# GpSimd multiplies both halves of a state by C in one 1024-column operation

## The chip, the cores and the metric

The kernel runs on one core of a Trainium2 chip. The core has five engines that run side by side and meet only at semaphores: TensorE (PE, matrix products into the memory PSUM), VectorE (DVE), ScalarE (ACT), GpSimd (POOL, which works on SBUF only) and SyncE (SP, which issues most transfers). Each engine takes its instructions strictly in the order in which they are written. The metric is the device time of one execution in microseconds (us), median of the runs.

## The reference, cut to what matters

The network has four layers of three blocks each, on 128 sequences of 64 tokens with 128 features. The change lies in the first block of the second layer, a selective state-space block. Cut down, it computes

```python
proj = einsum('bld,od->blo', x, W_in)
x_s, z, B_s, C_s, dt = split(proj)            # 256, 256, 16, 16, 8 wide
x_s = silu(conv4(x_s) + conv_b)
dt  = softplus(dt @ W_dt.T + b_dt)
A   = -exp(A_log)                             # 256 channels x 16 states
def step(h, inp):                             # over the 64 tokens
    dA = exp(dt_t[..., None] * A)
    h = dA * h + dt_t[..., None] * b_t[:, None, :] * u_t[..., None]
    y = einsum('bdn,bn->bd', h, c_t)          # sum over the 16 states
out = residual + ((y + x_s * D) * silu(z)) @ W_out.T, then a layer norm
```

What matters here: for each of the 16 states n, the scanned h is multiplied by C_n and added into y.

## The kernel before

The 8192 tokens are worked on in 16 groups of 512 (8 sequences). Channels lie on the 128 partitions and the 512 tokens of a group in the columns, so the 256 channels are two halves of 128x512. For a group there are 16 states and 32 steps; step s is half s % 2 of state n = s // 2. Groups 1 to 14 run in one hardware loop; group 0 and group 15 are written out apart. The order of the instructions on each engine is written out by hand, and every wait is a semaphore that counts up.

One step, in the names of the code (line numbers are those of the profile):

- PE copies row B_n over the partitions into PSUM (spread_b, L1480) and row C_n likewise (spread_c, L1487). There are two PSUM banks for B and only one for C.
- ACT copies C_n from PSUM to SBUF (L1035, tile wk(18 + n % 2)) and computes the decay exp(dt*A) of a step into PSUM (decay, L1026).
- DVE computes dt*u*B (product, L2174) and then the scan over the tokens (L2186), which writes h to wk(14 + h), one buffer for each half.
- POOL multiplies h by C_n (L674) into wk(16 + s % 2), one operation of 512 columns for each step.
- PE adds the product into one of two PSUM banks for y by multiplying it with the identity (L1522); each half is two instructions of the trace. These two are called Y(n) below.

The order on PE in state n is: C(n+1), B(n+2), the part start(n) of the next group, the wait for hc_ready of half 0, Y of half 0, the wait for half 1, Y of half 1. C(n+1) waits until ACT has copied C(n), and ACT's order is: copy C(n), decay of step 2n+1, decay of step 2n+2, then its own part start(n).

The next group's preparation is cut into slots, one for each state, and woven into all engines as start(slot). Slot 1 scales the tokens on DVE (L1777), slot 3 makes B and C (PE L1452, ACT L976, DVE L2091), slots 4 and 5 the convolution (8 matmul instructions each, PE L1460, then ACT L984), slots 6 and 7 the product for z (PE L1578, ACT L989), slot 8 and slots 9 and 10 the time step dt (PE L1468, ACT L993; PE L1473, DVE L2099). ACT's part of a slot waits for PE's part of the same slot and stands in ACT's queue before the copy C(n+1) and the decay of step 2n+3. At the end of a group hand_over runs on ACT (L1004 to L1013) and on DVE (L2112, L2115), and DVE then reads both y banks (L2202). The closing norm of the previous group (residual, L2126 to L2154) is woven into slots 0 to 8 on DVE. POOL also computes one small reciprocal root for each of the two norms (L635 after step 1, L666 after step 6).

Of the kernel before, what the change touches and what calls it, by code (L numbers as in the profile page):

```python
# [18 lines left out]
ALU = mybir.AluOpType  # L19
# [75 lines left out]
def per_group():  # L95

    units = {ph: a["units"] for ph, a in ATT.items()}
    pairs = {ph: 2 * n for ph, n in units.items()}
    tiles = {ph: m["tiles"] for ph, m in MOE.items()}
    every_phase = {ph: 1 for ph in range(12)}  # L100
    every = {ph: 1 for ph in range(12) if ph not in SPARSE}
    steps = {L1A: 2 * D_STATE}
    states = {L1A: D_STATE}
    return {
        "x_updated": every_phase, "var_ready": every, "rstd_ready": every,
        "xn_ready": every, "xnt_psum": every, "xnt_ready": every,
        "ctx_landed": {L0X: 16, L1X: 16, L2X: 16, L3X: 16}, "ctx_values_landed": {L1X: 32, L2X: 16},
        "ctx_psum": {L0X: 2, L1X: 1, L2X: 1}, "ctxt_ready": {L0X: 2, L1X: 1, L2X: 1},
        "row_landed": {L0X: 48, L1X: 32, L3X: 16}, "row_used": {L1X: 1, L3X: 1},
        "proj_psum": {L0A: 4, L0X: 4, L1A: 8, L2A: 3, L2X: 4, L3A: 4},  # L110
        "qt_ready": {ph: 1 for ph in ATT}, "kt_ready": {ph: 1 for ph in ATT if ph != L1X},
        "v_held": {L0A: 2, L0X: 2, L2X: 2, L3A: 2}, "v_ready": {**{ph: 1 for ph in ATT}, L2A: 1},
        "kbd_ready": {ph: 1 for ph in ATT},
        "scores_psum": pairs, "scores_read": pairs, "masked": {L0X: 8, L1X: 8}, "exp_ready": units,
        "summed": units, "rsum_ready": units, "probs_ready": units, "probst_psum": units, "probst_ready": units,
        "heads_psum": units, "ht_ready": {ph: 1 for ph in ATT}, "out_psum": every,
        "xn_kept": {L0X: 1}, "xn_moved_on": {L0X: 1}, "xnt_held": {ph: 1 for ph in MOE}, "cwt_held": {ph: 1 for ph in MOE},
        "logits_psum": {ph: 1 for ph in MOE}, "logits_shifted": {ph: 1 for ph in MOE},
        "logits_exp": {ph: 1 for ph in MOE},
        "cw_ready": {ph: 1 for ph in MOE}, "cwt_psum": {ph: 1 for ph in MOE}, "cwt_ready": {ph: 1 for ph in MOE},  # L120
        "gate_psum": tiles, "up_psum": tiles, "silu_ready": tiles, "h_ready": tiles, "down_done": tiles,
        "wbc_psum": tiles, "wbc_read": tiles,
        "yt_ready": {**{ph: 1 for ph in MOE}},
        **{name: {L1A: 1} for name in (
            "res_var_ready", "res_rstd_ready", "bc_high", "bc_rest", "bc_middle", "bc_held", "bc_ready", "held_moved",
            "dt_raw", "dt_soft", "xn_moved", "res_ready", "res_stats", "res_aggr", "res_scaled", "res_gained", "res_shifted")},
        "xs_raw": {L1A: 2}, "z_raw": {L1A: 2}, "dth_read": {L1A: 1}, "u_ready": {L1A: 1}, "zs_ready": {L1A: 1},
        "dtr_ready": {L1A: 1}, "soft_exp": {L1A: 1}, "soft_ready": {L1A: 1}, "dt_ready": {L1A: 1},
        "b_psum": states, "c_psum": states, "c_ready": states, "db_ready": steps,
        "da_ready": steps, "scan_ready": steps, "hc_ready": steps, "hc_used": steps,  # L130
        "ym_psum": {L1A: 1}, "ym_ready": {L1A: 1},
        "qk_shifted": {L2A: 2}, "qk_exp": {L2A: 2}, "qkt_psum": {L2A: 1}, "qkt_ready": {L2A: 1},
        "kv_psum": {L2A: 1}, "kv_ready": {L2A: 1}, "den_psum": {L2A: 1}, "y_ready": {L2A: 1},
        "dep_psum": {L3X: 1}, "dep_ready": {L3X: 1}, "u_scaled": {L3X: 1},
    }
# [63 lines left out]
def decoder(nc, d, out_dram, counts):  # L199
    ctx = ExitStack()  # L200
    with ctx:
# [55 lines left out]
        def wk(k, n=1):  # L257
            return work[:, k * 512:(k + n) * 512]
# [81 lines left out]
        bc_rest = soft_e[0:NBC, 0:512]  # L340
        bc_mid = soft_d[0:NBC, 0:256].bitcast(BF16)
        dtr = soft_r[0:8, 0:512]

        TURN = {L0A: OB, L3A: OB, L0X: banks[:, 7, :], L1X: banks[:, 7, :], L2X: OB}
        HEADS = NB
# [292 lines left out]
        def _(eng):  # L638
# [9 lines left out]
            def woven(ph, i, front):  # L648
# [12 lines left out]
                if ph == L1A:  # L661
                    late = late_of(ph, i)

                    def residual_rstd(at):
                        eng.wait_ge(*at("res_var_ready"))
                        eng.tensor_tensor(res_rstd[:, :], res_var[:, :], power[:, :], ALU.pow)\  # L666
                            .then_inc(S["res_rstd_ready"].sem, 1)

                    for s in range(2 * D_STATE):
                        eng.wait_ge(*at("scan_ready", s + 1))  # L670
                        eng.wait_ge(*at("c_ready", s // 2 + 1))
                        if s >= 2:
                            eng.wait_ge(*at("hc_used", s - 1))
                        eng.tensor_tensor(wk(16 + s % 2), wk(14 + s % 2), wk(18 + s // 2 % 2), ALU.mult)\  # L674
                            .then_inc(S["hc_ready"].sem, 1)
                        if s == 1 and front:
                            pool_rstd(front.at, eng, 1)
                        if s == 6 and late:
                            residual_rstd(late)
                    if not front:  # L680
                        residual_rstd(at)
                    return
# [44 lines left out]
        def _(eng):  # L727
# [235 lines left out]
            def mamba(ph, i, front):  # L963
# [67 lines left out]
                for n in range(D_STATE):  # L1031
                    eng.wait_ge(*at("c_psum", n + 1))
                    if n >= 2:
                        eng.wait_ge(*at("hc_ready", 2 * n - 2))
                    eng.activation(wk(18 + n % 2), banks[:, MAMBA_C, :], ACT.Copy)\  # L1035
                        .then_inc(S["c_ready"].sem, 1)
                    decay(2 * n + 1)
# [64 lines left out]
        def _(eng):  # L1102
# [333 lines left out]
            def mamba(ph, i, front):  # L1436
# [75 lines left out]
                for n in range(D_STATE):  # L1512
                    if n + 1 < D_STATE:
                        spread_c(n + 1, at)
                    if n + 2 < D_STATE:
                        spread_b(n + 2, at)
                    if front:
                        start(n)
                    for h in range(2):

                        eng.wait_ge(*at("hc_ready", 2 * n + h + 1))
                        ins = mm(banks[:, MAMBA_Y + h, :], ident, wk(16 + h), start=n == 0, stop=n == D_STATE - 1)  # L1522
                        ins.then_inc(S["hc_used"].sem, 1)
                if front:
                    first_spreads()
                else:
# [172 lines left out]
        def _(eng):  # L1699
# [380 lines left out]
            def mamba(ph, i, front):  # L2080
# [97 lines left out]
                for s in range(2 * D_STATE):  # L2178
# [2 lines left out]
                        product(s + 1)  # L2181
                    eng.wait_ge(*at("db_ready", s + 1))
                    eng.wait_ge(*at("da_ready", s + 1))
                    if s >= 2:
                        eng.wait_ge(*at("hc_ready", s - 1))
                    eng.tensor_tensor_scan(wk(14 + h), banks[:, MAMBA_DECAY + h, :], db[s % 3], 0.0,  # L2186
                                           ALU.mult, ALU.add).then_inc(S["scan_ready"].sem, 1)
                    if h == 1:
                        if late:
# [6 lines left out]
                            start(st)  # L2196
                if front:
                    hand_over()
                eng.wait_ge(*at("hc_used", 2 * D_STATE))
                eng.wait_ge(*at("held_moved"))  # L2200
                for h in range(2):
                    ins = STT(wk(12 + h), wk(4 + h), col(f"l1_d{h}"), banks[:, MAMBA_Y + h, :], ALU.mult, ALU.add)  # L2202
# [364 lines left out]
```

## Time and profile before

| | us |
|---|---|
| median of 3 runs (lowest to highest) | 7620.98 (7619.99 to 7622.12) |
| the profiled execution | 7623.55 |
| its span in the profile | 7621.7 |
| the state-space stage in the span | about 2045 to 3325 |

A line of the profile's first part gives an engine, its busy time, its share of the span and the number of its instructions. The span is the time from the first to the last instruction of the profiled execution; the profiled execution's own time is 1.85 us more. In a timeline a row is: start, duration, engine, line, operation, output<-input, shape, count, and in brackets the idle time of that engine just before and what ended it. Busy shares are means over stages with different limits, so the stage that is changed must be read by itself.

### The profile page before, as it was taken

What the parts mean: (1) busy time and instruction counts of PE and PEld (TensorE: products, weight loads), DVE (VectorE), ACT (ScalarE), POOL (GpSimd) and SP (SyncE); (2) the same over time, 40 slices, a digit from 0 to 9 for tenths busy, and PEclk for the clock granted to TensorE, in tenths of its full rate; (3) what the DMA queues carried; (4) which work ended last, traced back from release to release, by engine and by line L of the source; (5) the groups of instructions that cost most, each with busy time, mean ns of one, the idle gap of its engine ahead of it and who ended that gap; (6) DMA issues with size and microseconds to landing.
All of it is one profiled execution on the core that took longest, in us unless ns stands there. A gap on an engine that the chain in (4) does not pass through costs nothing.

```text
span 7621.7 us, 101014 instructions
## 1 busy us (share of the span) xinstructions
PE 5371.3 (70%) x32744; PEld 2924.6 (38%) x32744; DVE 4592.5 (60%) x9829; ACT 2710.1 (36%) x4311; POOL 2030.7 (27%) x1592
## 2 busy tenths in 40 slices
PE   3676666399377777755677777777799977665690
PEld 2444444255122222223333754444444434443240
DVE  4655455233499999987655666767566656665232
ACT  1433332133255555543332124444333334411230
POOL 1221111512455555532100002323100012212406
PEclk9887776699698989975688778888899978866895
DMA  4000000112000000011000000000000000020122
GB/s 152 0 0 19 24 25 10 56 55 64 25 0 0 0 0 0 0 26 35 18 0 0 0 7 9 11 8 10 2 0 0 0 28 0 0 66 15 61 76 70
DMA packets 196819, 166.10 MB, mean 22 GB/s; under 512 B 33018, under 2 KB 181323, under 8 KB 195925
## 3 DMA queue, kind: packets, MB, share of 16 engines
q1 hardware_dynamic: 180308, 130.92, 5.8%
q0 software_dynamic: 16384, 33.59, 1.6%
q8 instruction: 68, 1.11, 0.1%
q14 instruction: 59, 0.48, 0.0%
HBM read 122.47 MB, written 52.46 MB: 23 GB/s over the span
## 4 chain that ended last, share of the span: by engine, by line
issue 45%; PE 25%; POOL 13%; DVE 12%; DMA 2%; ACT 2%; DVEq 0%; POOLq 0%; SPq 0%; ACTq 0%
POOL work L629 4%; DVE work L2186 4%; PE banks L1673 3%; PE banks L1662 3%; PE banks L1665 3%; PE banks L1380 3%; PE banks L1365 3%; POOL moe_x L706 2%; PE banks L1347 2%; PE banks L1108 2%; POOL work L674 2%; PE banks L1460 1%; PE banks L1522 1%; POOL sel L629 1%; POOL work L718 1%
## 5 line engine op out<-in xcount | busy, mean ns | idle before, releaser
L674 POOL TENSOR_TENSOR work<-work 128x512 f32<-128x512 f32 x512 | 713.1, 1394 | 557.3 <-DVE work L2186 495.0
L1522 PE MATMUL banks<-work,squares 128*128 128x512 f32 x1024 | 632.2, 712 | 252.6 <-POOL work L674 250.8
L1859 DVE TENSOR_REDUCE att_small<-banks 128x8 f32<-128x512 f32 (+1 forms) x512 | 347.4, 679 | 467.5 <-PE banks L1204 467.5
L2398 DVE TENSOR_TENSOR sel<-sel,banks 128x512 f32<-128x512 f32 (+1 forms) x320 | 193.7, 606 | 701.1 <-PE banks L1665 665.6
L635 POOL TENSOR_TENSOR rstd<-vare,power 128x4 f32<-128x4 f32 x144 | 145.1, 1008 | 1693.7 <-DVE vare L1772 1689.1
L629 POOL TENSOR_TENSOR work<-work,att_small 128x1024 f32<-128x1024 f32 (+1 forms) x224 | 344.1, 1536 | 935.1 <-DVE att_small L1873 935.1
L820 ACT ACTIVATE work<-banks 128x1024 f32<-128x1024 f32 (+1 forms) x320 | 273.2, 854 | 711.9 <-PE banks L1216 711.5
L1026 ACT ACTIVATE banks<-work,l1w 128x512 f32<-128x512 f32 x512 | 350.7, 689 | 379.7 <-DVE work L2186 376.6
L1216 PE MATMUL banks<-squares,work 128*128 128x128 f32 x1408 | 260.3, 336 | 290.5 <-POOL work L629 290.3
L2186 DVE TENSOR_TENSOR_SCAN work<-banks,work 128x512 f32<-128x512 f32 x336 | 407.6, 1213 | 46.9 <-issue 46.1
L1522 PEld LDWEIGHTS banks<-work,squares 128*128 128x128 f32 x1024 | 175.8, 207 | 639.3 <-POOL work L674 609.0
L718 POOL DMA_INDIRECT work<-moe_y,rt x256 | 242.8, 948 | 663.0 <-DMA moe_y<-work 445.9
L2003 DVE TENSOR_TENSOR work<-work,banks 128x512 f32<-128x512 f32 (+1 forms) x304 | 208.5, 686 | 299.5 <-ACT work L900 290.6
L629 POOL TENSOR_TENSOR sel<-sel,att_small 128x1024 f32<-128x1024 f32 (+1 forms) x96 | 154.9, 1614 | 872.3 <-DVE att_small L1873 872.3
L1108 PE MATMUL banks<-squares,work 128*128 128x128 f32 x960 | 194.0, 334 | 271.7 <-DMA work<-moe_x 161.7
L1204 PE MATMUL banks<-work 32*64 32x256 f32 (+1 forms) x4096 | 306.6, 413 | 84.9 <-DVE work L1861 82.9
L1216 PEld LDWEIGHTS banks<-squares,work 128*128 128x128 f32 x1408 | 197.0, 170 | 423.6 <-POOL work L629 374.0
L1365 PE MATMUL banks<-xnt,small 128*128 128x512 f32 (+1 forms) x608 | 345.2, 651 | 10.7 <-ACT work L891 10.7
L900 ACT ACTIVATE work<-banks 128x512 f32<-128x512 f32 (+1 forms) x304 | 181.4, 597 | 462.4 <-PE banks L1365 462.0
L1347 PE MATMUL banks<-work,small 128*128 128x512 f32 (+1 forms) x608 | 323.0, 613 | 14.5 <-DVE work L2008 14.5
L1380 PE MATMUL banks<-xnt,small 128*128 128x512 f32 (+1 forms) x608 | 328.1, 621 | 0.0
L1216 PE MATMUL banks<-squares,sel 128*128 128x128 f32 x640 | 159.1, 424 | 237.0 <-POOL sel L629 236.3
(357 smaller groups left out, 12377.4 us busy)
## 6 DMA issues: line engine op xcount, KB each, us to landing
work<-in_ctx SPq DMA_DIRECT2D x32, 512.0 KB, 3.8
work<-moe_x SPq DMA_DIRECT2D x64, 256.0 KB, 2.9
moe_y<-work SPq DMA_DIRECT2D x64, 256.0 KB, 2.3
moe_x<-in_zeros SPq DMA_DIRECT2D x16, 640.0 KB, 39.4
sel<-in_ctx SPq DMA_DIRECT2D x32, 256.0 KB, 4.0
big<-in_ffn_l SPq DMA_DIRECT2D x1, 6144.0 KB, 21.1
big<-in_ffn_l SPq DMA_DIRECT2D x1, 5168.0 KB, 15.1
work<-in_mask_f SPq DMA_DIRECT2D x16, 256.0 KB, 3.1
```

The costliest lines, as they stand in the source:

```text
L629: eng.tensor_tensor(e, e, over(att_small[:, 2 + u % 2, 0:a.n // a.keys], a.keys), ALU.mult)\
L674: eng.tensor_tensor(wk(16 + s % 2), wk(14 + s % 2), wk(18 + s // 2 % 2), ALU.mult)\
L718: eng.indirect_dma_start(tokens_all[:, t, :], None, d["moe_y"][0:REGIONS * CAP // (2 if half else 1), :], bass.IndirectOffsetOnAxis(get_fr ...
L1026: eng.activation(banks[:, MAMBA_DECAY + h, :], wk(8 + h), ACT.Exp, scale=l1w[:, h, 4 + n:5 + n])\
L1108: ins = eng.transpose(dst[:, t * P:(t + 1) * P], src, ident)
L1216: ins = eng.transpose(probs_bank[:, j * P:(j + 1) * P], a.sc[u % 4][:, j * P:(j + 1) * P], ident)
L1347: mm(banks[:, 7, :], wd[0:r, f, :], wk(3 + f % 2)[0:r], start=f == 0, stop=f == tiles - 1).then_inc(S["down_done"].sem, 1)
L1365: mm(banks[0:r, 2 + f % 2, :], wg[:, f * P:f * P + r], xnt[:, :], start=True, stop=True)\
L1380: mm(banks[0:r, 4 + f % 2, :], wu[:, f * P:f * P + r], up_in, start=True, stop=True)\
L1522: ins = mm(banks[:, MAMBA_Y + h, :], ident, wk(16 + h), start=n == 0, stop=n == D_STATE - 1)
L1859: link(eng.tensor_reduce(mh, raw, AXX, ALU.max))
L2186: eng.tensor_tensor_scan(wk(14 + h), banks[:, MAMBA_DECAY + h, :], db[s % 3], 0.0, ALU.mult, ALU.add).then_inc(S["scan_ready"].sem, 1)
```

## The change

POOL now does one operation for each state, on both halves: 1024 columns, h of the two halves times C_n read twice. The scanned states and the products get two buffers each of two halves, alternating by state: wk(14, 2) and a part of big for h, wk(16, 2) and another part of big for the product. The semaphores hc_ready and hc_used count states and no longer steps. PE waits once in a state, for both halves, and then issues all of Y(n). The scans of state n wait for the product of state n-2. POOL's two small operations keep their places among the states (after state 0 and after state 3). Nothing is changed in what DVE, ACT and PE compute.

```diff
-        "da_ready": steps, "scan_ready": steps, "hc_ready": steps, "hc_used": steps,
+        "da_ready": steps, "scan_ready": steps, "hc_ready": states, "hc_used": states,
...
+        state_h = (wk(14, 2), big[:, 2, 0:1024])
+        state_hc = (wk(16, 2), big[:, 1, 0:1024])
...  GpSimd
-                    for s in range(2 * D_STATE):
-                        eng.wait_ge(*at("scan_ready", s + 1))
-                        eng.wait_ge(*at("c_ready", s // 2 + 1))
-                        if s >= 2:
-                            eng.wait_ge(*at("hc_used", s - 1))
-                        eng.tensor_tensor(wk(16 + s % 2), wk(14 + s % 2), wk(18 + s // 2 % 2), ALU.mult)\
-                            .then_inc(S["hc_ready"].sem, 1)
-                        if s == 1 and front:
+                    halves = lambda ap: ap.rearrange("p (h n) -> p h n", h=2)
+                    for n in range(D_STATE):
+                        eng.wait_ge(*at("scan_ready", 2 * n + 2))
+                        eng.wait_ge(*at("c_ready", n + 1))
+                        if n >= 2:
+                            eng.wait_ge(*at("hc_used", n - 1))
+                        eng.tensor_tensor(halves(state_hc[n % 2]), halves(state_h[n % 2]), times(wk(18 + n % 2), 2),
+                                          ALU.mult).then_inc(S["hc_ready"].sem, 1)
+                        if n == 0 and front:
                             pool_rstd(front.at, eng, 1)
-                        if s == 6 and late:
+                        if n == 3 and late:
                             residual_rstd(late)
...  ScalarE
                     if n >= 2:
-                        eng.wait_ge(*at("hc_ready", 2 * n - 2))
+                        eng.wait_ge(*at("hc_ready", n - 1))
                     eng.activation(wk(18 + n % 2), banks[:, MAMBA_C, :], ACT.Copy)\
...  TensorE
+                    eng.wait_ge(*at("hc_ready", n + 1))
                     for h in range(2):
-
-                        eng.wait_ge(*at("hc_ready", 2 * n + h + 1))
-                        ins = mm(banks[:, MAMBA_Y + h, :], ident, wk(16 + h), start=n == 0, stop=n == D_STATE - 1)
-                        ins.then_inc(S["hc_used"].sem, 1)
+                        ins = mm(banks[:, MAMBA_Y + h, :], ident, state_hc[n % 2][:, h * 512:(h + 1) * 512],
+                                 start=n == 0, stop=n == D_STATE - 1)
+                    ins.then_inc(S["hc_used"].sem, 1)
...  VectorE
-                    if s >= 2:
-                        eng.wait_ge(*at("hc_ready", s - 1))
-                    eng.tensor_tensor_scan(wk(14 + h), banks[:, MAMBA_DECAY + h, :], db[s % 3], 0.0,
+                    if st >= 2:
+                        eng.wait_ge(*at("hc_ready", st - 1))
+                    eng.tensor_tensor_scan(state_h[st % 2][:, h * 512:(h + 1) * 512], banks[:, MAMBA_DECAY + h, :], db[s % 3], 0.0,
                                            ALU.mult, ALU.add).then_inc(S["scan_ready"].sem, 1)
...
-                eng.wait_ge(*at("hc_used", 2 * D_STATE))
+                eng.wait_ge(*at("hc_used", D_STATE))
```

`times(ap, 2)` reads the same 512 columns twice, by a second dimension of stride zero.

## Rows read from the trace of the kernel before

**Rows 1.** First part of the page: engine, busy us (share of the span) xinstructions.
```profile
PE 5371.3 (70%) x32744; PEld 2924.6 (38%) x32744; DVE 4592.5 (60%) x9829; ACT 2710.1 (36%) x4311; POOL 2030.7 (27%) x1592
```
**Rows 2.** Windows, one group: length, busy us (instructions) by engine, clock, DMA.
```profile
2204.00:2283.00 79.00, 61.33 (x146) 21.52 (x144) 74.48 (x109) 45.55 (x68) 45.93 (x34) 0.93 0.00 0
```
**Rows 3.** Groups of instructions by shape, POOL: busy us, mean ns | idle before, releasers.
```profile
L674 POOL TENSOR_TENSOR work<-work 128x512 f32<-128x512 f32 x512 | 713.1, 1394 | 557.3 <-DVE work L2186 495.0 <-ACT work L1035 53.8 <-PE banks L1522 8.1
L629 POOL TENSOR_TENSOR work<-work,att_small 128x1024 f32<-128x1024 f32 x128 | 243.4, 1901 | 454.4 <-DVE att_small L1873 454.4
L629 POOL TENSOR_TENSOR work<-work,att_small 128x512 f32<-128x512 f32 x96 | 100.7, 1049 | 480.8 <-DVE att_small L1873 480.8
```
**Rows 4.** Timeline of group 2, slots 3 to 5, from step 7 on.
```profile
2219.52 1.21 DVE L2186 TENSOR_TENSOR_SCAN work<-banks,work 128x512 f32<-128x512 f32 x1
...
2221.44 1.26 POOL L674 TENSOR_TENSOR work<-work 128x512 f32<-128x512 f32 x1
...
2222.76 1.12 PE L1522 MATMUL banks<-work,squares 128*128 128x512 f32 x2 [1.07 <-POOL work L674]
...
2223.72 0.38 PE L1487 MATMUL banks<-rt,pick 96*128 96x512 bf16 x1
...
2229.68 1.22 DVE L2186 TENSOR_TENSOR_SCAN work<-banks,work 128x512 f32<-128x512 f32 x1 [2.63 <-issue]
...
2233.18 1.88 PE L1522 MATMUL banks<-work,squares 128*128 128x512 f32 x4
...
2234.89 0.38 PE L1487 MATMUL banks<-rt,pick 96*128 96x512 bf16 x1
```
**Rows 5.** Timeline of the same group, slot 7.
```profile
2241.36 0.60 ACT L989 ACTIVATE big<-banks 128x512 f32<-128x512 f32 x1 [1.18 <-PE banks L1578]
...
2242.33 0.70 ACT L1026 ACTIVATE banks<-work,l1w 128x512 f32<-128x512 f32 x1
...
2243.98 1.21 DVE L2186 TENSOR_TENSOR_SCAN work<-banks,work 128x512 f32<-128x512 f32 x1
```
**Rows 6.** Timeline of the same group, slots 8 and 9.
```profile
2245.27 1.64 POOL L674 TENSOR_TENSOR work<-work 128x512 f32<-128x512 f32 x1 [0.31 <-DVE work L2186]
...
2246.97 1.13 PE L1522 MATMUL banks<-work,squares 128*128 128x512 f32 x2 [0.46 <-POOL work L674]
...
2248.45 1.12 PE L1473 MATMUL banks<-sel,wdt 8*128 8x512 f32 x2
...
2249.61 0.75 DVE L2099 TENSOR_SCALAR work<-banks,cols 128x512 f32<-128x512 f32 x1 [0.40 <-PE banks L1473]
```
**Rows 7.** Timeline of the same group, from C(15) to the hand-over.
```profile
2268.75 0.38 PE L1487 MATMUL banks<-rt,pick 96*128 96x512 bf16 x1
...
2269.16 0.60 ACT L1035 ACTIVATE work<-banks 128x512 f32<-128x512 f32 x1
...
2270.84 0.61 ACT L1004 ACTIVATE rt<-rt 96x512 bf16<-96x512 bf16 x1
...
2276.59 1.32 DVE L2115 TENSOR_TENSOR work<-work,big 128x1024 f32<-128x1024 f32 x1 [0.88 <-ACT big L1010]
```
**Rows 8.** Timeline of VectorE, last group: scans four steps apart, and the end.
```profile
3292.50 1.21 DVE L2186 TENSOR_TENSOR_SCAN work<-banks,work 128x512 f32<-128x512 f32 x1
...
3299.35 1.21 DVE L2186 TENSOR_TENSOR_SCAN work<-banks,work 128x512 f32<-128x512 f32 x1
...
3312.47 1.19 DVE L2186 TENSOR_TENSOR_SCAN work<-banks,work 128x512 f32<-128x512 f32 x1
3316.33 1.40 DVE L2202 SCALAR_TENSOR_TENSOR work<-work,cols,banks 128x512 f32<-128x512 f32 x2 [2.67 <-PE banks L1522]
```
**Rows 9.** Timeline, the same DVE operation beside POOL's products and without them; then POOL beside DVE.
```profile
2230.82 2.05 DVE L2142 TENSOR_SCALAR xnt<-xnt,res_mv,res_rstd 128x128 f32<-128x128 f32 x4
...
3324.47 1.11 DVE L2142 TENSOR_SCALAR xnt<-xnt,res_mv,res_rstd 128x128 f32<-128x128 f32 x4 [1.12 <-POOL res_rstd L666]
...
2265.57 2.16 POOL L674 TENSOR_TENSOR work<-work 128x512 f32<-128x512 f32 x1 [0.31 <-DVE work L2186]
```
**Rows 10.** Timeline of PE: one half of Y in slot 1, at the lower clock.
```profile
2211.66 2.08 PE L1522 MATMUL banks<-work,squares 128*128 128x512 f32 x2 [0.54 <-POOL work L674]
```

## The prediction

> **What bounds the kernel now.** I read the page first, then the changed stage by windows, then POOL's groups by shape, then one group's timeline. Over the whole span no engine is full: PE 70%, DVE 60%, POOL 27% [rows 1]. Those are means over twelve stages. In the stage that is changed, one group of 79.0 us has DVE busy for 74.5 us, PE 61.3, POOL 45.9 and ACT 45.6 [rows 2]. So DVE, with its products and scans, sets the pace here, and it stands still for 4.5 us of a group. The timeline names the largest parts: 2.63 us at step 11 [rows 4], 0.40 us before L2099 of slot 9 [rows 6] and 0.88 us before L2115 in the hand-over [rows 7]. None of them is a wait for POOL. POOL itself waits mostly for the scans, 495.0 of 557.3 us [rows 3]: it is late by design and idle in between. What the change saves on POOL is therefore worth nothing by itself. What counts is the moment at which PE gets a state's product, because PE works in order and everything it has to supply next stands behind Y(n).
>
> **One operation of 1024 columns.** The trace has none with two full inputs. Nearest: 128x512 of this line, most of them near 1.27 us (1.26 in the first POOL row of [rows 4]; the mean is 1.39 us, stretched beside DVE work) [rows 3, 4]. L629, with a small second input, takes 1.049 us for 512 and 1.901 us for 1024 columns, 0.85 us for 512 more and 0.20 us fixed [rows 3]. With the same 0.20 fixed, 1.27 becomes 2 x 1.07 + 0.20 = 2.34; scaling by 1.901/1.049 gives 2.30. I take 2.35. The lower bound is the 1.90 of L629, the upper bound twice 1.27 = 2.54.
>
> **When Y comes (the main term).** Call E the end of a state's second scan. Before, POOL started half 1 at about E + 0.1 and PE had half 0 already added, so after POOL's 1.27 us only one half was left. After it PE spreads C 0.96 us behind the start of that half (2222.76 to 2223.72). Now both halves finish 2.35 us after E + 0.1, and four matmul instructions run instead of two: four start C 1.71 us behind their start where nothing was waited for (2233.18 to 2234.89), that is 0.43 us for one, so 0.86 us for the two more [rows 4]. So everything PE issues after Y(n), C(n+2), B(n+3) and start(n+1), comes later by D = (T - 1.27) + 0.86 = T - 0.41 = 1.94 us for T = 2.35.
>
> **Where 1.94 us is covered and where not.** In a state without extra DVE work the path is E, 0.1, POOL 2.35, 0.05, Y and C 1.82, 0.41 to ACT's copy of C, 0.59 for it, 0.70 for the decay of the fourth step on, 0.05: 6.1 us [rows 4, 5, 7]. DVE reaches that scan by itself 3299.35 - 3293.71 = 5.64 us after E [rows 8]. So 0.45 us is missing in two states; the slots' DVE work covers it, of which any two neighbouring slots of a middle group have at least one operation, such as L2099's 0.75 us [rows 6]. What is not covered are the paths that go through start(n+1) and the one at the end:
> - Slot 5, step 11. DVE already waits 2.63 us. ACT stands in slot 4 until PE has done the convolution, which stands behind Y(3). Before, POOL took step 7 at 2221.44 although its scan ended at 2219.52 + 1.21 = 2220.73, because L666 lay between [rows 4]. Now L666 comes after the operation, so it starts 0.61 us earlier and the shift is 1.94 - 0.61 = 1.33 us. All of it adds to the wait. (In slot 3 DVE's L2091 waits for PE too, up to 1.94 us; that stall lies ahead of this one and is swallowed by it.)
> - Slot 7, step 17. z passes PE, ACT L989, the copy of C(8), then the decay, done at 2242.33 + 0.70 = 2243.03; the scan starts at 2243.98 [rows 5]. Spare 0.95, so 1.94 - 0.95 = 0.99 us is lost.
> - Slot 9. L2099 follows PE's dt product directly and waits already (0.40 us) [rows 6]. Behind Y(8) it is 1.94 us later, all lost.
> - Hand-over. C(15) at 2268.75 + 1.94 = 2270.69; copy 0.41 later, 0.59 + 0.69 for copy and last decay, so L1004 starts at 2272.38, not 2270.84. DVE's L2115 waits for the end of this ACT chain already [rows 7]: 1.54 us lost. Y(15) ends at about the same moment, so it adds nothing more.
>
> Sum of a group: 1.33 + 0.99 + 1.94 + 1.54 = 5.8 us. Group 0 has no residual work on DVE and is not looser; I count it as the others: 15 x 5.8 = 87.0 us. The last group has no next group: three times 0.45 = 1.35 us in its states 9 to 15, and at its end DVE waits 2.67 us for PE [rows 8], which grows by 1.08 (POOL) + 0.86 (half 0 of Y) = 1.94. Together 3.3 us.
>
> **What is moved or added at no cost.** The second buffers let a scan wait for the product of state n-2 whole; it is done 2.45 us after E and the scan comes more than 3.4 us after E. Behind that scan stand only DVE's own instructions. Without this cover it would cost DVE the difference. ACT's copy C(n) waits for the same product, but C(n) itself comes later, behind Y(n-2). L635 starts at most 1.08 us later, behind state 0's operation, and DVE's L1777 reads it only after two more scans, 3.4 us. Fewer waits and 16 fewer POOL operations a group (16 x 0.20 = 3.2 us of POOL time) lie beside DVE: nothing. The rest of the network is untouched.
>
> **Sum.** 87.0 + 3.3 = 90.3 us on the profiled 7623.55 (span 7621.7 and 1.85 around it) gives 7713.9; the median of the runs lies 2.6 lower than the profiled execution, so 7711. With T = 1.90, D is 1.49 and a group loses 0.88 + 0.54 + 1.49 + 1.09 = 4.0: 60 + 2.5 = 63, time 7684. With T = 2.54, D is 2.13 and the group's sum 6.56: 98 + 4 = 102, time 7723.
>
> **The rivals.**
> 1. PE falls to its lower level of clock. The stage has 0.93 of full speed now [rows 2]; one half of Y took 2.08 us at the lower level against 1.12 [rows 10, 4], so four instructions cost some 1.7 us more, and all of them now lie on the path. If longer gaps before Y put two of the four places at the lower clock, 3.4 us a group more: 15 x 3.4 = 51, time 7762. For: PE will wait in one long piece. Against: its work in a state stays, and slots 4 to 11 keep it loaded. "TensorE: Matmul & The Clock Gate" of the Trainium skill (Part 1) says that the gate follows how busy PE has recently been, which is this rival's mechanism. Chance 0.14.
> 2. Faster: DVE's own operations get shorter. L2142 takes 2.05 us beside POOL's products and 1.11 without them [rows 9]. If POOL's single operation missed L2142 and L1777, which has the same form, 2 x 0.94 = 1.9 us a group would come back, 15 x 1.9 = 28 us: 7593 if the four places cost nothing. It decides from where their sum, 4T - 3.6, falls under 1.9, at T = 1.38; the lower bound is 1.90, and the operation starts right at E, where those DVE operations start too. The "GPSIMD Engine Reference" of the Trainium skill (section 1) says that the SBUF interface is shared, with contention for DVE operations in a two-port mode or with two SBUF inputs; the trace agrees, 2.05 against 1.11 us. Chance 0.06.
> 3. No change: the slack I read from one group is not typical, or Y x4 overlaps with the wait more than I think; 7616 to 7630. For: DVE's own load is unchanged. Against: slots 5, 9 and the hand-over have DVE waiting on exactly this path already. Chance 0.08.
> 4. The operation is slower than two: reading C twice or standing beside DVE work (a 512 took 2.16 us beside L2106 [rows 9]) makes T 3.3 in most states. Four places x 0.95 x 15 = 57 more: 7768. Chance 0.07.
>
> **How the numbers follow.** The forecast has 0.65, with a range of its own of 7684 to 7735. Only changes above 0.2%, 15 us, can be told from none. Slower: 0.65 + 0.14 + 0.07 = 0.86; same 0.08; faster 0.06. The range 7650 to 7765 leaves out rivals 2 and 3 (0.14) and about half of 4 and a little of 1.
>
> **What would show it.** L674 has 256 operations of 128x1024 of about 2.35 us. A group is near 85 us with DVE still busy some 74.5. The wait at step 11 is near 4.0 us, L2099 of slot 9 waits near 2.3, L2115 near 2.4, and a new wait of about 1 us stands before step 17; C(n+2) comes about 4.3 us after E. I am wrong if DVE's waits stay while the time rises (then DVE's operations grew), if T is near 1.9, or if the granted clock of the stage falls clearly below 0.93.

## The result, and the profile after

The change makes the kernel slower: 7880.9 us median (7874.0 to 7882.8, 4 runs) against 7620.5, a ratio of 1.034 with a 95% interval of 1.0327 to 1.0353. That is 260 us where 90 were forecast. The direction was right, the size was not, and the time lies outside the range. The spans of the two profiled executions, 7621.7 and 7872.2 us, differ by 250.5.

First the changed operation itself, by shape as in [rows 3] (busy us, mean ns | idle before, releasers):

```profile
L677 POOL TENSOR_TENSOR work<-work 128x1024 f32<-128x1024 f32 x128 | 322.4, 2519 | 616.1 <-DVE work L2189 525.4 <-ACT work L1038 73.1 <-PE banks L1524 17.5
L677 POOL TENSOR_TENSOR big<-big,work 128x1024 f32<-128x1024 f32 x128 | 315.9, 2468 | 270.7 <-DVE big L2189 251.6 <-PE banks L1524 19.1
```

The view of line L677 gives its shortest and median instance:

```profile
L677 POOL TENSOR_TENSOR work<-work x128: 2338/2352/3246, 2047.0 to 3554.2; 128x1024 f32<-128x1024 f32 x128
```

POOL did what it was meant to do: 638.3 us in 256 operations instead of 713.1 in 512, one of them 2.35 us in the median and up to 3.2. None of the 75 us came back in the time.

Now the 14 middle groups as one window each, before and after: length, busy us (instructions) of PE, PEld, DVE, ACT, POOL, granted clock, DMA. These two rows are [rows 2] taken over all 14 groups.

```profile
2119.60:3252.50 1132.90, 880.08 (x2016) 312.47 (x2016) 1056.98 (x1541) 650.81 (x967) 655.33 (x476) 0.90 0.00 0
```
```profile
2134.20:3489.20 1355.00, 952.15 (x2016) 369.74 (x2016) 1130.85 (x1541) 645.25 (x967) 586.94 (x252) 0.81 0.00 0
```

Divided by 14: a group grew from 80.9 to 96.8 us, by 15.9. DVE's busy time grew by 5.3 us, from 75.5 to 80.8, with the same 1541 instructions, and its standstill by 10.6 us, from 5.4 to 16.0. The clock granted to TensorE fell from 0.90 to 0.81 of full speed, that is, more of the stage at 1.2 GHz instead of 2.4. The last group, to the end of its L2204 (now L2207), grew by 9.2 us (66.4 to 75.6) and the first by some 14.5. Two things were in the result that the sum did not have: DVE's own instructions became longer, and PE ran more at its lower clock.

Where DVE stands still is read from its groups by shape over the 14 middle groups (busy us, mean ns | idle before, releasers). The scans of even states write to work and those of odd states to big; step 11 belongs to state 5 and step 17 to state 8. After the change:

```profile
L2102 DVE TENSOR_SCALAR work<-banks,cols 128x512 f32<-128x512 f32 x28 | 20.8, 742 | 62.0 <-PE banks L1476 62.0
L2094 DVE TENSOR_TENSOR big<-banks,rt 96x512 f32<-96x512 f32 x14 | 9.6, 687 | 29.2 <-ACT rt L979 29.2
L2177 DVE TENSOR_TENSOR work<-work,banks 128x512 f32<-128x512 f32 x294 | 197.4, 671 | 19.4 <-PE banks L1483 18.0
L2189 DVE TENSOR_TENSOR_SCAN work<-banks,work 128x512 f32<-128x512 f32 x154 | 187.4, 1217 | 31.7 <-ACT banks L1029 31.0
L2189 DVE TENSOR_TENSOR_SCAN big<-banks,work 128x512 f32<-128x512 f32 x140 | 170.3, 1216 | 34.1 <-ACT banks L1029 16.3 <-issue 15.2 <-DVE sel L2177 2.4
L2115 DVE TENSOR_TENSOR work<-work,sel 128x1024 f32<-128x1024 f32 x14 | 30.2, 2160 | 20.8 <-ACT sel L1009 20.8
L2118 DVE TENSOR_TENSOR work<-work,big 128x1024 f32<-128x1024 f32 x14 | 17.2, 1225 | 7.0 <-ACT big L1013 6.5
L2141 DVE TENSOR_SCALAR res_var<-res_mv 128x4 f32<-128x4 f32 x14 | 19.2, 1373 | 0.5
L2145 DVE TENSOR_SCALAR xnt<-xnt,res_mv,res_rstd 128x128 f32<-128x128 f32 x56 | 45.4, 872 | 0.0
L1780 DVE TENSOR_SCALAR rt<-xs,mv,rstd 128x128 f32 x56 | 40.9, 790 | 1.8
L1775 DVE TENSOR_SCALAR vare<-mv 128x4 f32<-128x4 f32 x14 | 10.2, 727 | 0.5
```

and before:

```profile
L2099 DVE TENSOR_SCALAR work<-banks,cols 128x512 f32<-128x512 f32 x28 | 20.6, 737 | 5.5 <-PE banks L1473 5.5
L2186 DVE TENSOR_TENSOR_SCAN work<-banks,work 128x512 f32<-128x512 f32 x294 | 356.7, 1213 | 45.0 <-issue 45.0
L2112 DVE TENSOR_TENSOR work<-work,sel 128x1024 f32<-128x1024 f32 x14 | 20.5, 1462 | 0.8 <-ACT sel L1006 0.8
L2115 DVE TENSOR_TENSOR work<-work,big 128x1024 f32<-128x1024 f32 x14 | 18.2, 1301 | 14.3 <-ACT big L1010 14.3
L2138 DVE TENSOR_SCALAR res_var<-res_mv 128x4 f32<-128x4 f32 x14 | 2.4, 170 | 0.5
L2142 DVE TENSOR_SCALAR xnt<-xnt,res_mv,res_rstd 128x128 f32<-128x128 f32 x56 | 28.6, 571 | 0.0
L1777 DVE TENSOR_SCALAR rt<-xs,mv,rstd 128x128 f32 x56 | 25.9, 520 | 1.8
L1772 DVE TENSOR_SCALAR vare<-mv 128x4 f32<-128x4 f32 x14 | 2.4, 169 | 0.5
```

Behind the second bar stands the idle time: the dt product's reader (slot 9) waits 62.0 us in 14 groups instead of 5.5, L2094 of slot 3 and the products behind B have joined it, and the scans wait 65.8 us instead of 45.0; all of these hang on what PE supplies behind Y. The hand-over (L2115 and L2118, before L2112 and L2115) grew less, from 15.1 to 27.8 us. In front of the bar stands the mean: the operation on four columns, L2141, takes 1373 ns instead of 170, which cannot be its own work. Not every DVE operation is longer: the scans, which also read PSUM, keep theirs (1217 and 1216 ns against 1213).

The timeline of one group, slot 2, shows both causes at once:

```profile
2250.11 2.34 POOL L677 TENSOR_TENSOR work<-work 128x1024 f32<-128x1024 f32 x1 [4.51 <-ACT work L1038]
...
2251.11 1.37 DVE L2141 TENSOR_SCALAR res_var<-res_mv 128x4 f32<-128x4 f32 x1
...
2252.51 3.78 PE L1524 MATMUL banks<-work,squares 128*128 128x512 f32 x4 [4.00 <-POOL work L677]
...
2256.08 0.63 PE L1490 MATMUL banks<-rt,pick 96*128 96x512 bf16 x1
```

L2141 ends at 2252.48, and POOL's operation at 2252.45: the small instruction stood until POOL was done. Its line is much the same in all middle groups, 1372 ns in the median and 1378 at most. And Y's four instructions take 3.78 us, so C comes 3.57 us behind their start and not the 1.82 of the sum; PE had stood for 4.00 us ahead of them. The windows of this group show the clock: 0.69 in slots 1 to 3, 1.00 in slots 4 and 5, where the convolutions fill PE, and 0.78 from 2290 to 2310 us, slots 9 to 12.

```profile
2239.60:2258.50 18.90, 13.45 (x24) 4.89 (x24) 16.11 (x28) 5.92 (x9) 8.09 (x6) 0.69 0.00 0
2258.50:2274.00 15.50, 13.98 (x35) 6.08 (x36) 14.05 (x18) 8.22 (x14) 5.63 (x3) 1.00 0.00 0
...
2290.00:2310.00 20.00, 14.28 (x27) 4.73 (x25) 14.48 (x18) 8.91 (x14) 9.42 (x4) 0.78 0.00 0
```

Over the 14 groups Y is slow in the even states (products in work) and less so in the odd ones (products in big). After the change, and before:

```profile
L1524 PE MATMUL banks<-work,squares 128*128 128x512 f32 x448 | 345.3, 915 | 283.3 <-POOL work L677 283.3
L1524 PE MATMUL banks<-big,squares 128*128 128x512 f32 x448 | 255.8, 699 | 78.6 <-POOL big L677 78.4
```
```profile
L1522 PE MATMUL banks<-work,squares 128*128 128x512 f32 x896 | 558.2, 718 | 222.5 <-POOL work L674 221.6
```

Slot 9 of the same group, the place of [rows 6]:

```profile
2288.64 3.68 PE L1524 MATMUL banks<-work,squares 128*128 128x512 f32 x4 [2.75 <-POOL work L677]
...
2292.16 0.38 PE L1490 MATMUL banks<-rt,pick 96*128 96x512 bf16 x1
...
2293.84 0.75 DVE L2102 TENSOR_SCALAR work<-banks,cols 128x512 f32<-128x512 f32 x1 [4.02 <-PE banks L1476]
```

The chain is the one that was forecast, POOL, Y(8), C(10), dt product, L2102, but Y runs at the lower clock: C starts 3.52 us behind Y's start.

### The profile page after: what moved, and what is told of

Read it like the earlier page. It is cut to its first block, busy times and chain, and to the rows that moved or that the text cites. A ratio compares the mean times of both kernels' runs of the same rounds, so it can differ in the third digit from the quotient of the medians.

```text
span 7872.2 us, 100026 instructions
## 1 busy us (share of the span) xinstructions
PE 5443.8 (69%) x32744; PEld 2983.6 (38%) x32744; DVE 4673.9 (59%) x9829; ACT 2701.9 (34%) x4311; POOL 1956.9 (25%) x1336
## 3 DMA queue, kind: packets, MB, share of 16 engines
q8 instruction: 68, 1.11, 0.1%
## 4 chain that ended last, share of the span: by engine, by line
issue 43%; PE 28%; POOL 14%; DVE 9%; ACT 3%; DMA 2%; POOLq 0%; SPq 0%; DVEq 0%; ACTq 0%
PE banks L1524 4%; POOL work L631 4%; PE banks L1676 3%; PE banks L1665 3%; PE banks L1668 3%; PE banks L1383 3%; PE banks L1368 2%; POOL moe_x L709 2%; PE banks L1350 2%; POOL work L677 2%; PE banks L1111 2%; DVE work L2189 2%; POOL big L677 2%; POOL sel L631 1%; POOL work L721 1%
## 5 line engine op out<-in xcount | busy, mean ns | idle before, releaser
L1524 PE MATMUL banks<-work,squares 128*128 128x512 f32 x512 | 388.1, 901 | 317.0 <-POOL work L677 317.0
L677 POOL TENSOR_TENSOR work<-work 128x1024 f32<-128x1024 f32 x128 | 322.4, 2519 | 616.1 <-DVE work L2189 525.4
L677 POOL TENSOR_TENSOR big<-big,work 128x1024 f32<-128x1024 f32 x128 | 315.9, 2468 | 270.7 <-DVE big L2189 251.6
L1524 PE MATMUL banks<-big,squares 128*128 128x512 f32 x512 | 291.7, 698 | 94.4 <-POOL big L677 94.1
L1350 PE MATMUL banks<-work,small 128*128 128x512 f32 (+1 forms) x608 | 323.6, 615 | 14.5 <-DVE work L2011 14.5
```

Of the source, the lines that this page charges most:

```text
L677: eng.tensor_tensor(halves(state_hc[n % 2]), halves(state_h[n % 2]), times(wk(18 + n % 2), 2), ALU.mult).then_inc(S["hc_ready"].sem, 1)
L1350: mm(banks[:, 7, :], wd[0:r, f, :], wk(3 + f % 2)[0:r], start=f == 0, stop=f == tiles - 1).then_inc(S["down_done"].sem, 1)
L1524: ins = mm(banks[:, MAMBA_Y + h, :], ident, state_hc[n % 2][:, h * 512:(h + 1) * 512], start=n == 0, stop=n == D_STATE - 1)
```

## The experiments

Two theories. **A, order and clock on PE:** the standstill comes from what stands behind Y in PE's queue; it is later by POOL's extra time and by half 0 of Y, and the long wait lowers the clock on top. **B, the port:** a DVE instruction that needs the SBUF port shared with GpSimd stands until the running GpSimd operation ends, so an operation of double length holds DVE longer. The rivals were that the new place of the buffers or the length of POOL's work as such carries the loss. In e6 and e7 POOL leaves out half of the products' columns, so these two kernels do not compute the network; they serve as measurements alone. The table gives the median, the ratio to the kernel before with its interval, and for the 14 middle groups the time, DVE busy and DVE still per group (windows divided by 14) and the granted clock.

| run | us | ratio (95%) | group | DVE busy | DVE still | clock |
|---|---|---|---|---|---|---|
| before | 7620.5 | | 80.9 | 75.5 | 5.4 | 0.90 |
| the change | 7880.9 | 1.034 (1.0327 to 1.0353) | 96.8 | 80.8 | 16.0 | 0.81 |
| e1, change, Y late | 7680.3 | 1.0074 (1.0057 to 1.0091) | 84.9 | 79.9 | 5.0 | 0.90 |
| e2, before with four buffers, Y late | 7587.2 | 0.9954 (0.9937 to 0.9970) | 78.5 | 75.5 | 3.0 | 0.84 |
| e3, before, one wait for both halves | 7731.1 | 1.0142 (1.0125 to 1.0159) | 87.4 | 78.1 | 9.2 | 0.86 |
| e4, change, two operations of 512 | 7878.9 | 1.0336 (1.0319 to 1.0353) | 96.9 | 79.5 | 17.4 | 0.82 |
| e5, change, PE kept busy | 7796.9 | 1.0231 (1.0214 to 1.0248) | 92.2 | 81.1 | 11.0 | 0.92 |
| e6, change, 2 x 256 columns | 7674.4 | 1.0072 (1.0055 to 1.0089) | 84.5 | 75.7 | 8.8 | 0.89 |
| e7, e1 with 2 x 256 columns | 7598.1 | 0.9972 (0.9963 to 0.9982) | 79.4 | 75.3 | 4.1 | 0.88 |
| e8, before with four buffers | 7619.6 | 0.9998 (0.9988 to 1.0008) | 80.9 | 75.5 | 5.4 | 0.91 |

The ratios of e1 to e8 are against executions of the kernel before that were measured together with them, 7622.1 us in the median.

**e1: the change with Y issued one state late.** The wait and the two products of Y(n) are put into add_state(n).

```diff
+                def add_state(n):
+                    eng.wait_ge(*at("hc_ready", n + 1))
...
                     if front:
                         start(n)
-                    eng.wait_ge(*at("hc_ready", n + 1))
...
+                    if n >= 1:
+                        add_state(n - 1)
+                add_state(D_STATE - 1)
```

> The changed kernel with one edit on PE: Y(n-1) is issued in state n behind C(n+1), B(n+2) and start(n), so that nothing that PE supplies stands behind the product of the newest state. POOL's operation of 1024 columns stays. In the changed kernel DVE stands still 10.6 us a group longer than before and is busy 5.3 us longer. Theory A (order on PE): the longer standstill comes from what stands behind Y, with the lower clock on top; it goes, some 15 x 10.6 = 159 us, and about 7720 us are left, DVE still busy near 80.8 us a group. Theory B (the port): DVE instructions that need the SBUF port shared with POOL stand until POOL's operation ends; this run keeps that, so the DVE busy growth of 5.3 us a group must stay. Rival (the product's place in big, or POOL's own length, holds everything): the time stays near 7880.

Measured: 7680.3 us, 200 us faster than the change; DVE still 5.0 us a group, busy 79.9.

```profile
2120.30:3309.40 1189.10, 865.28 (x2016) 330.57 (x2016) 1119.10 (x1542) 649.42 (x966) 598.10 (x252) 0.90 0.00 0
```

The whole added standstill (16.0 to 5.0) goes with one edit to PE's order while POOL's operation stays as it is, so A holds. What remains over the kernel before in the middle groups is DVE busy time: 79.9 against 75.5, 4.4 us a group. That is what B expects, and e7 tests it. The clock came back to 0.90 as well, so this run does not part the order from the clock. The time is 40 us below the expected one. Of the standstill of before, the wait in front of the scans fell from 3.2 to 1.0 us a group, and 2.2 us came in at the group's end, in front of the reader of y (L2210, 30.5 us in 14 groups).

**e2: the kernel before with the four buffers and Y late.** POOL keeps 512 columns for each step; DVE's scan is edited as POOL's operation is, and PE's order as in e1.

```diff
-                        if s >= 2:
-                            eng.wait_ge(*at("hc_used", s - 1))
-                        eng.tensor_tensor(wk(16 + s % 2), wk(14 + s % 2), wk(18 + s // 2 % 2), ALU.mult)\
+                        if s >= 4:
+                            eng.wait_ge(*at("hc_used", s - 3))
+                        eng.tensor_tensor(half_of(state_hc, s), half_of(state_h, s), wk(18 + s // 2 % 2), ALU.mult)\
```

> The kernel before (POOL's 512 columns for each step) with the four half buffers of the change and with Y(n-1) issued behind C(n+1), B(n+2) and start(n). Theory A: the waits that the kernel before already has behind Y shrink too: the convolution of slot 4 starts some 2 us earlier (2224.15 was bound by Y(3)), L2099 loses its 0.40 us; 2.4 us a group, 36 us: 7585. Theory B: DVE's busy time stays at 75.5 us a group as before. Rival: the kernel before is bound by DVE's own work and ACT only, 7620.

Measured: 7587.2 us, faster than both kernels, within 3 us of the expectation. The wait of 3.2 us a group before the scan of step 11 is gone (0.7 us a group is left before scans), and so is the one before the dt product's reader.

```profile
2113.10:3212.30 1099.20, 886.25 (x2016) 344.79 (x2016) 1056.54 (x1542) 649.55 (x966) 655.61 (x476) 0.84 0.00 0
```

The group of these scans by shape, 9.5 us idle in 14 groups:

```profile
L2196 DVE TENSOR_TENSOR_SCAN big<-banks,work 128x512 f32<-128x512 f32 x140 | 170.6, 1219 | 9.5 <-DVE sel L2184 9.5
```

The clock is 0.84, lower than before, and yet the time is 33 us better. This fits a clock that matters only where PE's matmuls lie on DVE's path; no run has this order at a higher clock.

**e3: the kernel before, PE waits for both halves.**

```diff
+                    eng.wait_ge(*at("hc_ready", 2 * n + 2))
                     for h in range(2):
-
-                        eng.wait_ge(*at("hc_ready", 2 * n + h + 1))
```

> The kernel before with one edit: PE waits for both halves' products before it issues half 0 of Y, POOL as before. What stands behind Y comes 0.86 us later (two matmul instructions). Theory A without the clock: 0.86 at step 11, nothing at slot 7 (spare 0.95), 0.86 at slot 9, 0.46 in the hand-over: 2.2 us a group, 33 us, 7653. Theory A with the clock (one long wait of PE for each state is what lowers it): granted clock of the stage well below 0.90 and some 100 us more, 7700 to 7750. Theory B: DVE busy time unchanged.

Measured: 7731.1 us, 109 us slower than before, with POOL's operation of 512 columns untouched. DVE is still 9.2 us a group instead of 5.4 and the clock is 0.86. The sum without the clock gave 33 us, and the time lies in the range of the version with it, 7700 to 7750. That is in part luck: of the 6.4 us that a group grew, the standstill has 3.8, against 2.2 by order alone. The other 2.6 us are DVE busy time, which was expected unchanged. Other DVE operations are slow now than before: L2105 took 2075 ns in the mean, L2111 1772 and L2107 1439, against 1198, 1462 and 1198 of the same lines before. That they fell beside POOL's work at other moments is the likely reason, and it is not tested.

**e4: the change with two operations of 512 columns.**

```diff
-                        eng.tensor_tensor(halves(state_hc[n % 2]), halves(state_h[n % 2]), times(wk(18 + n % 2), 2),
-                                          ALU.mult).then_inc(S["hc_ready"].sem, 1)
+                        for h in range(2):
+                            c = slice(h * 512, (h + 1) * 512)
+                            ins = eng.tensor_tensor(state_hc[n % 2][:, c], state_h[n % 2][:, c], wk(18 + n % 2), ALU.mult)
+                        ins.then_inc(S["hc_ready"].sem, 1)
```

> The changed kernel with POOL's operation of 1024 columns split into two of 512 back to back, both after the second scan, signalled once. T grows from 2.35 to about 2.55, all else is the same. Theory A (only the moment of Y counts): 0.2 us later at four places, 12 us more, 7893. Theory B (DVE instructions stand until the running POOL operation ends): the 128x4 operation in slot 2 and the four-part scalings wait for 1.27 at most instead of 2.35, so DVE's busy time falls by some 2 to 3 us a group and the time to 7850 to 7865.

Measured: 7878.9 us, the change's own time within the interval, so neither number of the expectation was met. Each theory had the direction of its quantity right, and the two cancelled. The small operation is released by the end of the first half:

```profile
2254.61 2.48 POOL L679 TENSOR_TENSOR work<-work 128x512 f32<-128x512 f32 x2 [4.26 <-ACT work L1040]
...
2255.61 0.29 DVE L2143 TENSOR_SCALAR res_var<-res_mv 128x4 f32<-128x4 f32 x1
```

It ends at 2255.90, and the first of the two operations near 2254.61 + 1.24 = 2255.85; in all, its median is 292 ns against 1372. DVE's busy time fell by 1.3 us a group, less than the 2 to 3 expected, since the four-part scalings now stood for both operations in turn. The standstill grew by 1.4 us, where 0.8 was expected from the longer T (the pair took 2.48 us in the row shown, the one operation 2.34). The likely reason for the rest is that DVE waits for PE anyway and waits at the next supply for what it saved at the port; it is not shown.

**e5: the change with PE kept busy.** Products of zero weights go into the y bank ahead of the wait.

```diff
+                    if n >= 1 and n not in (4, 5):
+                        for _ in range(1 if n in (2, 3, 6, 7, 8, 9, 10) and front else 2):
+                            mm(banks[:, MAMBA_Y, :], col("zero").broadcast_to([P, P]), squares[:, 0:4, :],
+                               start=False, stop=False)
                     eng.wait_ge(*at("hc_ready", n + 1))
```

> The changed kernel with PE kept busy ahead of its wait in each state but 0, 4 and 5: one or two products of zero weights, added into the y bank (0.86 us each at the upper clock), placed behind start(n). They leave the result as it is and lie where PE waited 1.5 to 4 us. Theory A1 (the lower clock carries a large part of the loss): the stage's granted clock rises from 0.81 to 0.95 or more and the time falls by 50 to 120 us, to 7760 to 7830; what stays is the order and the port. Theory A2 (the clock matters little here, only T and the order): the clock rises and the time stays within 20 us of 7880, or rises by what the added work delays.

Measured: 7796.9 us. Added work on PE makes the kernel 84 us faster.

```profile
2130.00:3420.10 1290.10, 1057.60 (x2548) 435.93 (x2548) 1135.63 (x1542) 642.38 (x966) 587.61 (x252) 0.92 0.00 0
```

The clock went from 0.81 to 0.92 (0.95 or more was expected), DVE's standstill from 16.0 to 11.0, its busy time stayed. A1 holds. With the clock near the one of before, the added standstill is 11.0 - 5.4 = 5.6 us a group. It lies here:

```profile
L2193 DVE TENSOR_TENSOR_SCAN work<-banks,work 128x512 f32<-128x512 f32 x154 | 187.1, 1215 | 28.2 <-ACT banks L1029 26.2 <-DVE sel L2181 2.0
L2193 DVE TENSOR_TENSOR_SCAN big<-banks,work 128x512 f32<-128x512 f32 x140 | 169.7, 1212 | 35.1 <-issue 35.1
L2119 DVE TENSOR_TENSOR work<-work,sel 128x1024 f32<-128x1024 f32 x14 | 36.1, 2579 | 15.0 <-ACT sel L1009 15.0
L2106 DVE TENSOR_SCALAR work<-banks,cols 128x512 f32<-128x512 f32 x28 | 21.0, 750 | 33.5 <-PE banks L1476 32.5
L2122 DVE TENSOR_TENSOR work<-work,big 128x1024 f32<-128x1024 f32 x14 | 17.2, 1225 | 1.5
L2098 DVE TENSOR_TENSOR big<-banks,rt 96x512 f32<-96x512 f32 x14 | 9.6, 687 | 20.6 <-ACT rt L979 20.6
```

The dt product's reader (L2106) waits 33.5 us in 14 groups, 2.4 a group, instead of 0.4.

**e6: the change with POOL on 256 columns of each half.** The other 256 columns of the products are left out.

```diff
-                        eng.tensor_tensor(halves(state_hc[n % 2]), halves(state_h[n % 2]), times(wk(18 + n % 2), 2),
+                        eng.tensor_tensor(halves(state_hc[n % 2])[:, :, 0:256], halves(state_h[n % 2])[:, :, 0:256],
+                                          times(wk(18 + n % 2)[:, 0:256], 2), ALU.mult).then_inc(S["hc_ready"].sem, 1)
```

> The changed kernel with POOL multiplying only the first 256 columns of each half (the other columns of the products are left out); order, waits and PE's work are the same. T falls from 2.35 to near 1.27. Theory A: the moment of Y is then that of the run in which PE waited for both halves of the kernel before, so the same time, 7700 to 7740, and the other 150 us of the loss belong to T's 1.08 us. Theory B: DVE busy falls from 80.8 to 76 to 78 us a group. Rival (the place of the new buffers, or PE's reads from big): the time stays above 7800.

Measured: 7674.4 us, so 206 of the 260 us hang on the length of POOL's operation, at the same order, buffers and waits. The clock came back with it, from 0.81 to 0.89. DVE busy is 75.7, a little under the expected 76 to 78. The time is below the expected 7700 to 7740 and 57 us below e3, though the last half's product comes at the same distance from its scan in both. The expectation missed that e3 has more POOL work, 641.1 us against 351.0 in the middle groups, and DVE's busy time is 2.4 us a group higher there, 36 of the 57 us.

**e7: e1 with 2 x 256 columns.** Here too the other columns of the products are left out. To the edit of e1 comes

```diff
+                        eng.tensor_tensor(halves(state_hc[n % 2])[:, :, 0:256], halves(state_h[n % 2])[:, :, 0:256],
+                                          times(wk(18 + n % 2)[:, 0:256], 2), ALU.mult).then_inc(S["hc_ready"].sem, 1)
```

> The run with the changed operation and Y issued late (7680, DVE busy 79.9 and still 5.0 us a group), with POOL multiplying only the first 256 columns of each half (the rest left out). Y's moment no longer matters there, so only the port is left. Theory B: DVE instructions stand until POOL's running operation ends, so with T = 1.27 DVE's busy time falls to about 76 us a group and the time by 15 x 4 = 60 us, to 7600 to 7625. Rival (DVE is slowed by its own outputs lying in big, or by something else of the change): DVE busy stays near 80 and the time near 7680.

Measured: 7598.1 us, 82 us below e1.

```profile
2118.40:3230.20 1111.80, 857.59 (x2016) 339.34 (x2016) 1053.99 (x1541) 648.93 (x966) 355.98 (x252) 0.88 0.00 0
```

DVE's busy time falls from 79.9 to 75.3 us a group, 4.6 x 15 = 69 of the 82 us. Y's moment plays little part in this pair (the standstill is 5.0 and 4.1 us), and the outputs lie in the same place: B holds, and the place of the buffers is out.

**e8: the kernel before with the four buffers, nothing else.** It is e2 with PE's old place of Y:

```diff
-                        ins = mm(banks[:, MAMBA_Y + h, :], ident, wk(16 + h), start=n == 0, stop=n == D_STATE - 1)
+                        ins = mm(banks[:, MAMBA_Y + h, :], ident, half_of(state_hc, 2 * n + h), start=n == 0, stop=n == D_STATE - 1)
```

> The kernel before with the change's two buffers each for states and products, POOL still 512 columns for each step and PE in its old order. Expected by every theory: 7620 within 8 us, since no wait of before was for a buffer (POOL waited 8.1 us in all for PE). If it is faster by more, the buffers and not the order carry the gain of 7587.

Measured: 7619.6 us, no difference. The gain of e2 is the order.

## Why the prediction missed: step by step

- **What bounds.** Right. DVE sets the pace of the stage, none of its waits of before was one for POOL, and what POOL saves is worth nothing (75 us of its busy time gone).
- **T.** Right in the median, 2.35 us; the mean is 2.49.
- **The path behind Y.** The mechanism was right: e1 removes the whole added standstill by taking Y out from in front of PE's supplies. At a clock near that of before, e5 has 5.6 us of added standstill a group, against 5.8 of the sum. That the two agree is largely luck, for the places do not (e5 minus before, divided by 14). Only slot 9 came out, 2.0 us against 1.94. Slots 3 and 5, L2094 (L2098 in e5) and the scans of the odd states, have 0.8 against 1.33: slot 3 waits 1.5 us, and step 11 gives back only 0.7 of it and does not swallow it. The scans of the even states and the products between scans have 2.9 against the 0.99 of step 17. The hand-over has 0.1 against 1.54. And e5 has DVE busy longer and PE doing extra work.
- **The clock.** Failed, in chance and in size. It stood as rival 1 with 0.14 and 51 us, as something that may come instead of the forecast. It came on top, and the prediction's own sign for it, a clock clearly below 0.93, was there: e5 gives back 84 us, with 5.0 us less standstill in a middle group. The price took 1.7 us for four instructions, where [rows 10, 4] give 2 x 0.96 = 1.92, and at two places; in the group shown Y ran wholly or mostly at the lower level in slots 0, 2, 6, 8, 10 and 14, and some C and B behind it too (0.63 us against 0.38). The step was to read 0.93 [rows 2], one group's value, as a property of the stage (the 14 groups have 0.90) and to put the clock at nothing in the sum. It moves with the order and the waits: 0.86 in e3, where PE waits once for both halves. The number of waits alone does not set it, though: e1 also waits once in a state and has 0.90, and e2 waits twice and has 0.84. What sets it between these runs stays open. The page "TensorE: Matmul & The Clock Gate" of the Trainium skill (Part 1), which the prediction named, says that the throttled state is the default and that activity releases it. The trace of the change and of e5 agree: 0.81 with PE waiting up to 4.4 us at a time, 0.92 with work put into these waits.
- **The fixed cost of DVE's work.** Failed: the sentence that fewer POOL operations beside DVE cost nothing put at zero what is 5.3 us a group. DVE's busy time rose by that much, 4.7 of it in five lines: L2145 1.2, L2141 1.2, L1780 1.1, L2115 0.7, L1775 0.6 (differences of the rows above divided by 14). [Rows 9] had it: L2142 takes 2.05 us beside POOL and 1.11 alone. The prediction read it as a slowdown that might be relieved, in rival 2, so its sign was wrong too. It is a wait until POOL's operation ends, so it grows with T: e1 against e7 gives 82 us for T from 2.35 to 1.27. The page "SBUF — State Buffer" of the Trainium skill (section "Who interferes with whom") states such a rule for VectorE instructions in a 2-port mode: whoever issues first gets the shared pair for the whole instruction and the other fully blocks. The trace agrees in what it shows, L2141 starting 1.00 us behind POOL's operation and ending 0.03 us behind it.
- **The last group.** Failed: 9.2 us against 3.3. DVE's wait at its end grew by 1.83 us (2.67 to 4.50), as forecast (1.94); the rest goes with a longer DVE busy time (63.6 to 66.9 us) and a lower clock (0.95 to 0.86), the same two as above.

Added up for a middle group: order and T at the clock of before 5.6, port 5.3, clock 5.0 (16.0 - 11.0), together 15.9 us. They must add up, as the clock's part is what the standstill of the change has over e5; the sum does not prove the parts. They are not independent either, as e4 shows, where 1.3 us less busy time came with 1.4 us more standstill; so this is an account at one point and not three separate prices. Open is how the 5.6 would divide between the second half of Y and POOL's extra time: e3 and e6 differ in POOL's work as well as in T.

## What to carry to other kernels

Before two operations are merged, look at what stands behind their reader in an in-order queue. The merged one delivers its first half later, and everything behind the reader pays. Moving the reader one turn back needs a second buffer; it was worth 33 us on the kernel before, and with it the merged kernel is still 93 us behind (e1 against e2). Read the length of a GpSimd operation as the time for which a VectorE instruction like the scalings here, which works on SBUF alone, may stand, so that longer can be worse even when the total falls. Do not take TensorE's granted clock as fixed when its order or waits change: it was 0.90 before and 0.81 to 0.92 in the runs here, and where its matmuls lie on the path, their price at the lower level belongs into the range.

## What was unexpected in the hardware

A VectorE operation on 128x4 elements took 1373 ns in the mean beside POOL's long operation, 292 when that was cut in two (median) and 170 in the kernel before, where it met only the last 0.12 us of one. And adding 532 matmul instructions of zero weights to the 2016 of the middle groups (2548 in the row of e5) made the kernel 84 us faster, by raising the granted clock from 0.81 to 0.92; in e2, with Y behind the supplies, a clock of 0.84 came with the fastest of these kernels.
